# Five small operations instead of six between a root and its scale and shift

**Profiler page.** The page is one execution under the profiler, slowest core; times in us unless marked ns, Lnnn a source line. Parts: engine busy times, 40 slices in busy tenths (PEclk is TensorE's granted clock), DMA queues, the critical chain, the costliest instruction groups (busy, mean ns, idle before and its releaser), DMA issues.

```text
span 3095.1 us, 76496 instructions
## 1 busy us (share of the span) xinstructions
PE 2856.5 (92%) x28676; PEld 1816.6 (59%) x28676; DVE 2803.7 (91%) x5372; ACT 2160.3 (70%) x3969; POOL 2185.4 (71%) x2322
## 2 busy tenths in 40 slices
PE   4789999999999999999999999999999999999996
PEld 2456666656656566556666666556566565566664
DVE  6769999989999999999999999999999999999985
ACT  4657767767777777677777777777767767777771
POOL 5657767767777767777777777777777776777773
PEclk9889999999999999999999999999999999999998
DMA  8998888878888888888888888888888888888866
GB/s 244 235 236 244 227 233 230 246 210 241 235 234 225 230 231 236 230 237 234 231 225 238 235 229 235 231 226 234 234 234 238 224 232 232 236 226 236 237 176 179
DMA packets 966561, 712.45 MB, mean 230 GB/s; under 512 B 102958, under 2 KB 904750, under 8 KB 966126
## 3 DMA queue, kind: packets, MB, share of 16 engines
q1 hardware_dynamic: 511534, 383.52, 45.7%
q10 hardware_dynamic: 405504, 201.38, 22.3%
q0 software_dynamic: 49152, 122.65, 16.1%
HBM read 259.73 MB, written 220.81 MB: 155 GB/s over the span
## 4 chain that ended last, share of the span: by engine, by line
DVE 30%; POOL 21%; DMA 16%; issue 13%; PE 11%; ACT 5%; ACTq 2%; SPq 1%; DVEq 0%; POOLq 0%
DMA BT<-H 16%; POOL H L654 15%; PE PS L751 6%; DVE H L478 6%; DVE X L495 6%; DVE BT L518 6%; DVE BN L487 5%; PE PS L784 4%; POOL H L676 3%; POOL BT L668 3%; ACT Z L568 3%; ACT H L565 2%; ACTq L579 2%; DVE X L459 1%; DVE TMP L428 1%
## 5 line engine op out<-in xcount | busy, mean ns | idle before, releaser
L751 PE MATMUL PS<-H,BAND 128*128 128x512 f16 x6912 | 1575.8, 387 | 19.3 <-POOL H L676 11.0
L751 PEld LDWEIGHTS PS<-H,BAND 128*128 128x128 f16 x6912 | 1019.2, 150 | 552.7 <-issue 109.5
L784 PE MATMUL PS<-BT,BAND 118*32 118x512 f16 x21504 | 1265.6, 391 | 57.2 <-issue 35.6
L676 POOL TENSOR_TENSOR H<-Z,H 128x512 f16<-128x512 f32 x768 | 841.7, 1097 | 645.6 <-ACT Z L568 644.7
L784 PEld LDWEIGHTS PS<-BT,BAND 118*32 118x32 f16 x21504 | 767.8, 132 | 506.9 <-issue 161.8
L654 POOL TENSOR_SCALAR H<-X,RB 128x512 f16<-128x512 f32 x768 | 890.5, 1171 | 79.5 <-DVE RB L449 67.5
L565 ACT ACTIVATE H<-X,RB 128x512 f16<-128x512 f32 x768 | 619.6, 807 | 464.3 <-DVE H L478 442.0
L518 DVE COPY BT<-BT 39x4256 f16<-39x4256 f16 x384 | 578.9, 1508 | 137.7 <-DMA BT<-H 127.8
L568 ACT ACTIVATE Z<-X,RB 128x512 f32<-128x512 f32 x768 | 616.0, 802 | 0.0
L548 ACT ACTIVATE Z<-X,RB 128x512 f32<-128x512 f32 x768 | 561.5, 803 | 30.6 <-issue 24.1
L495 DVE SCALAR_TENSOR_TENSOR X<-PS,SC,X 128x512 f32<-128x512 f32 x768 | 527.5, 740 | 23.8 <-PE PS L751 23.6
(11 more groups left out here) (49 smaller groups left out, 461.0 us busy)
## 6 DMA issues: line engine op xcount, KB each, us to landing
X<-in_x SPq DMA_DIRECT2D x768, 256.0 KB, 4.6
out_y<-X ACTq DMA_DIRECT2D x768, 256.0 KB, 6.2
BT<-H POOLq DMA_DIRECT2D x384, 162.1 KB, 4.8
BT<-H POOLq DMA_DIRECT2D x384, 149.6 KB, 4.9
BT<-H SPq DMA_DIRECT2D x576, 99.8 KB
BT<-H SPq DMA_DIRECT2D x384, 62.3 KB
BT<-H SPq DMA_DIRECT2D x192, 83.1 KB
rows<-v_all SPq DMA_DIRECT2D x8, 1638.0 KB, 13.2
```

Of the source, the lines that this page charges most:

```text
L676: g.tensor_tensor(part(H1, n, 1, img, O1, P1), Z[:, img, :].rearrange("p (c w) -> p c w", c=CC), part(H1, n, 0, img, O1, P1), ALU.subtract ...
L751: last = mm(PA[:, ch, :], band[:, j, ws, :], data[:, :, O1 - 1 + j:O1 - 1 + j + W], start=k == 0, stop=k == 3 * K1 - 1)
L784: last = mm(banks2(n)[b * BL:(b + 1) * BL, ch, :], band[:, j, :], rows, start=j == 0, stop=j == K2 - 1, tile_position=(0, b * BL))
```

**Timings so far.**

| what | value |
|---|---|
| time, median of 3 runs | 3099.36 us (3096.78 to 3108.79) |
| the profiled execution's own time | 3096.89 us |
| its span | 3095.1 us |
| DVE busy | 2803.7 us, 91% |
| PE busy | 2856.5 us, 92% |
| POOL busy | 2185.4 us, 71% |
| ACT busy | 2160.3 us, 70% |

**Reference program.**

```python
def _gn(v, G=32, eps=1e-5):
    B_, C_, H_, W_ = v.shape
    g = v.reshape(B_, G, C_ // G, H_, W_)
    m = jnp.mean(g, axis=(2, 3, 4), keepdims=True)
    s = jnp.var(g, axis=(2, 3, 4), keepdims=True)
    return ((g - m) / jnp.sqrt(s + eps)).reshape(v.shape)

x = x + _L0_conv_ref(_gn(x), L0_conv_k)        # depthwise 3x3
x = x + _L1_conv_ref(_gn(x), L1_conv_weight)   # depthwise 7x7, the weight averaged over its four rotations
```

**Modification.** After the reciprocal `r` of the root of `s`, the kernel before forms `s*r`, `s*r*r`, `1.5 - 0.5*s*r*r`, the scale `ZS*r*(...)` and the shift. `FIN`, the number of counts per unit, goes from 10 to 9; every wait that uses it follows.

```diff
-        FIN = 10
+        FIN = 9
...
                 v.reciprocal(tmp[:, 4], tmp[:, 3]).then_inc(f, 1)
                 dve.wait_ge(f, u * FIN + 5)
-                v.tensor_tensor(tmp[:, 0], tmp[:, 2], tmp[:, 4], ALU.mult).then_inc(f, 1)
+                v.scalar_tensor_tensor(tmp[:, 0], tmp[:, 4], -0.5 * ZS, tmp[:, 2], ALU.mult, ALU.mult).then_inc(f, 1)
                 dve.wait_ge(f, u * FIN + 6)
                 v.tensor_tensor(tmp[:, 1], tmp[:, 0], tmp[:, 4], ALU.mult).then_inc(f, 1)
                 dve.wait_ge(f, u * FIN + 7)
-                v.tensor_scalar(tmp[:, 5], tmp[:, 1], -0.5, 1.5, ALU.mult, ALU.add).then_inc(f, 1)
+                v.scalar_tensor_tensor(rb[:, 0], tmp[:, 1], 1.5 * ZS, tmp[:, 4], ALU.add, ALU.mult).then_inc(f, 1)
                 dve.wait_ge(f, u * FIN + 8)
-                v.scalar_tensor_tensor(rb[:, 0], tmp[:, 4], ZS, tmp[:, 5], ALU.mult, ALU.mult).then_inc(f, 1)
-                dve.wait_ge(f, u * FIN + 9)
                 v.scalar_tensor_tensor(rb[:, 1], mean, -1.0, rb[:, 0], ALU.mult, ALU.mult).then_inc(f, 1)
```

**Estimate beforehand.** No single engine was taken as the bound; a ring of waits through DVE, POOL and DMA sets each unit's period. Two thirds of at most 25.6 us, 17 us, comes off, giving 3,082 us, range 3,070 to 3,097 us.

**After the run.** Run time went down by 0.52%.

The kernel after takes 3085.3 us (median of 11 runs, 3073.54 to 3092.15) against 3096.83 us for the kernel before (11 runs, 3087.69 to 3108.79). The ratio is 0.9948, with a 95% interval of 0.9931 to 0.9965: 16.1 us faster, 10.8 to 21.4 us by the interval. The two medians lie 11.5 us apart, which is inside that interval.

A forecast was written before the change was run, and what follows sets the result against it.

The forecast's parts named there:

- The size of a step: In DVE's serial chains, each removed operation saves its 0.20 us start-to-start step, at most 25.6 us over 128 chains.
- Changing the form costs nothing: In DVE's chains, the two-input form with a scalar takes 0.16 us like the plain product, so nothing extra.
- Two thirds of it on the path: Of DVE's 25.6 us over both layers, two thirds reaches the kernel's time: 17 us, or 0.27 us a unit.
- the missing third: In layer 0, DVE reaches the next conv2 add 0.20 us sooner, but part of that turns into waiting for DMA.
- Layer 1's step passes on whole: POOL waits for layer 1's last small operation (63 times, 67.5 us), so its 0.20 us passes round the ring of waits.
- The way to a slower kernel: POOL's sooner gathers hit other transfers, DVE's waits grow 0.4 us or more, ending at 3,105 us; slower by over 0.5%: 0.07.

**Why the prediction was right in its time and wrong in its layers.**

**The main cause.** DVE runs its program in order and has work for 91% of the span. The kernel works in 64 units, and in each of them DVE runs the chain of small operations twice, once for each of the two normalisation layers; the change takes one step out of each, 128 steps out of DVE's order. In the profiled executions DVE's busy time fell by 23.5 us (2803.7 to 2780.2), DVE's idle time rose by 9.4 us, and the span fell by 14.1 us, at the same mean granted clock of TensorE (0.975). Over 11 runs of each kernel the gain is 16.1 us (ratio 0.9948, 0.9931 to 0.9965). That time in DVE's order is what these operations cost was shown in layer 0 by adding some: five more small products in layer 0, placed behind the operation that releases scale and shift, so that no other engine was released later in that unit by the chain, made the kernel 58.0 us slower, for 60.4 us of DVE's order; placed ahead of it, 53.0 us.

**The size of a step: right, a little too large.** The prediction charged 0.20 us for each operation, from start to start, and 25.6 us for 128. The group from reciprocal to shift fell from 134.5 to 116.4 us of busy time, 18.1 us, and 128 gaps between neighbours (4.4 us) went with it: 22.5 us. The removed line alone had 22.6 us of busy time before:

```profile
L445 DVE TENSOR_SCALAR TMP<-TMP 128x4 f32<-128x4 f32 x128 | 22.6, 176 | 4.4
```

The other 4.5 us came back in the lines that stayed: of their instances 17 took over 0.2 us before and 19 after, and the longest grew (up to 1.1 us beside a median of 0.16 us). All 19 ran beside a subtraction on POOL and ended within 0.03 us of its end. The fixed cost is what makes such an operation worth removing: with four elements per partition a product, a product with a constant and the two-input form with a scalar each have a median of 0.16 to 0.17 us. The Trainium skill, page "Perfetto Trace Analysis", section "Optimizing Scalar/DVE Operations", puts the fixed access cost of a VectorE instruction on SBUF at about 60 ns and the profiled latency at about twice that; here the instruction took 160 ns and the step 200 ns, and the measurement decides.

**Changing the form costs nothing: right by the medians.** The scalar-and-two-input operations have medians of 0.16 us, as the plain products have.

**Two thirds of it on the path: right as a sum, and in part by luck.** The prediction counted 17 us, and 16.1 us were measured, 0.63 of 25.6 us; the interval allows 0.42 to 0.84, and the medians alone give 11.5 us, 0.45. The two thirds were an estimate, put together from a layer 1 that passes all on and a layer 0 that loses a part, and that division was wrong. The reason given for the missing third, that part of the time turns into waiting for DMA, fits the trace: DVE's wait for the gathers into BT (the blocks of rows for the second convolution) rose from 127.8 to 132.8 us, and several smaller waits with it. These 5.0 us alone do not show it, as the same wait was 132.2 and 133.0 us in single traces of the kernel with work added to layer 0; the added work of the next paragraph shows such a trade in layer 1.

**Layer 1's step passes on whole: wrong.** The prediction said so because POOL waits for that chain's result in nearly every unit, and it put the loss in layer 0, to waiting for DMA. With all three steps of the Newton refinement left out of layer 1 alone (38.4 us of DVE's order by the 0.20 us step) the kernel gained 14.3 us, 8.7 to 20.2, so most did not pass on. Added products showed the reverse of the prediction: five more small products in each unit of layer 1, ahead of the release of scale and shift, took 77.7 us of DVE and cost 31.6 us; five more in layer 0 took 60 us of DVE and cost 53.0 to 58.0 us. The trace has the reason in what DVE does next. Behind layer 1's chain come the copies in BT, and they wait for a gather that was issued before this chain. One such place in the kernel before:

```profile
1554.47 0.16 DVE L449 SCALAR_TENSOR_TENSOR RB<-ST,RB 128x4 f32<-128x4 f32 x1
1555.90 3.24 DVE L518 COPY BT<-BT 39x4256 f16<-39x4256 f16 x2 [1.27 <-DMA BT<-H]
```

Between 100 and 3000 us of the kernel before, DVE sat idle ahead of those copies in 28 of 62 units, 46.4 us in all; with the five products ahead of layer 1's release it was 14.5 us, in 15 of 61. Of the 46.1 us of added work that did not reach the time, 31.9 us are found here. In the other direction the wait was 53.3 us with the change and 55.2 us with layer 1's Newton step left out. That fits, but it was 40.9 to 51.3 us in three traces with only layer 0 altered, so single traces cannot size a growth of a few us. Behind layer 0's chain the addition of the second convolution's result starts with no wait (61 of 61 units), so there is nothing right behind it to take the time up. POOL's wait for scale and shift did get shorter, from 67.5 to 52.9 us, but a shorter wait on one engine is not a shorter kernel: with layer 1's Newton step left out that wait was 35.1 us and the gain 14.3 us, with layer 0's left out it was 68.9 us and the gain 22.0 us. The idea that layer 1's release carries the change falls with this.

**The way to a slower kernel: did not come.** The prediction allowed that POOL's gathers, issued sooner, run into other transfers and DVE's wait for them grows by 0.4 us or more in most units. Their median time from issue to landing went from 4.8 and 4.9 us to 4.7 and 4.9 us, and DVE's wait for them grew by 5.0 us over 64 units.

**What stays open.** Removing does not mirror adding in layer 0: with its three steps left out the gain was 22.0 us (14.0 to 29.8) of 38.4, a share of 0.57 (0.80 by the medians, 30.9 us apart), while added products cost about 0.9 of their time. A part of that difference may be TensorE's clock: with products added, in either layer, its mean granted value was 0.964 to 0.967 instead of 0.975 in the profiled executions, and PE's work took 20.3 to 28.6 us longer; with steps left out the clock did not change. So the cost of the added products may hold more than time in DVE's order. No run held the clock, and how much of the PE time reached the kernel's time is not shown. As PE's work grew by 24.6 and 28.6 us with the products in layer 0 and by 20.3 and 28.0 us with those in layer 1, it does not account for the difference between the layers. The intervals of the two removals (14.0 to 29.8 us in layer 0, 8.7 to 20.2 us in layer 1) overlap, so which layer gives more of the 16.1 us of the change is not measured. Nor is it excluded that in layer 1 a part comes from the sooner release: the products placed behind the release took more of DVE (109.2 us, not 77.7) for about the same loss (28.2 us).

**What to carry to other kernels.**

On an engine that works in order and is nearly always busy, price a small operation by its start-to-start step, and then look at what that same engine does next: a next instruction that already waits for something takes a part of the saving, one that starts at once passes it on. A long list of waits of another engine for the operation's result is weaker evidence than that. Where the effect of one step is near the spread of the runs, adding five steps in the same place, ahead of and behind the release, makes it visible. Read from the trace how long the added steps really took before comparing two such runs: here the same 320 products took 60.4 to 109.2 us by their place, and PE's clock moved as well.

**What was not expected of the hardware.**

The same product of 128 x 4 elements took 161 ns on average in layer 0 and 314 ns in layer 1 behind the release, where POOL's normalise runs beside it. The timeline of DVE and POOL at one such place (the five products in one row, POOL's four instructions in another):

```profile
1524.58 0.16 DVE L450 SCALAR_TENSOR_TENSOR RB<-ST,RB 128x4 f32<-128x4 f32 x1
1524.66 1.72 DVE L453 TENSOR_TENSOR TMP<-TMP 128x4 f32<-128x4 f32 x5
...
1524.85 5.11 POOL L659 TENSOR_SCALAR H<-X,RB 128x512 f16<-128x512 f32 x4 [1.02 <-DVE RB L450]
```

Five products take 1.72 us here. The Trainium skill, page "SBUF — State Buffer", section "SBUF: two separate sides", says that VectorE with two SBUF inputs and GpSimd (reading SBUF) share a pair of ports, that whichever starts first has it for its whole instruction, and that the other is blocked until then. The trace agrees on the length of a wait. Taken one by one, the two POOL instructions beside these products took 0.76 us each (the other two of the four ran beside the copies and took 1.8 us), and the product that began at 1525.07 us and took 0.56 us ended 0.01 us after the first of them. Of the 320 products 126 took over 0.25 us, and each of them ended within 0.02 us of the end of a POOL instruction. By their recorded times another 126 also ran beside a POOL instruction and took less, so not every meeting cost a wait.

Ahead of the release it happens less often, but a single wait can be longer: 57 of the 320 products there took over 0.25 us, all beside a subtraction on POOL, and the longest 1.06 us.

```profile
2886.66 1.09 POOL L681 TENSOR_TENSOR H<-Z,H 128x512 f16<-128x512 f32 x1 [1.13 <-ACT Z L573]
2886.71 1.06 DVE L442 TENSOR_TENSOR TMP<-TMP 128x4 f32<-128x4 f32 x1
```

In layer 0 no POOL computation ran beside the products, and none of the 320 took over 0.17 us, ahead of the release or behind it. No run changed POOL's work to test it. The consequence is plain in the account above: moving small work of DVE behind a release can make it dearer, because it then runs beside the engine that was released.
